# Expert layers in units of two tiles, first layer as three products of rounded halves

### What is the reference?

```python
x = x + xattn(ctx, ctx, layernorm(x), mask, W_merge, b_merge)   # 32 batches of 128 rows, width 128
h = layernorm(x).reshape(-1, 128)                                # 4096 rows, float32
logits = h @ router_w + router_b                                 # 8 experts
max_prob, max_ind = max and argmax of softmax(logits, axis=1)
for e in range(8):
    a, g = split(h @ w1[e], 2, axis=1)                           # w1[e]: 128 x 1024
    y = silu(a) * g @ w2[e]                                      # w2[e]: 512 x 128
    out = where((max_ind == e)[:, None], y, out)
x = x + (out * max_prob).reshape(x.shape)
```

### Which lines change?

Two tiles of one expert form a pair (256 rows). A pair's weights `wexp` and its transposed rows are each split into a part rounded to float32r (`whi`, `hthi`, by ScalarE) and the remainder (`wlo`, `htlo`, by VectorE). The first layer of a pair is, for each of eight column blocks, three products of 256 moving columns: hi*hi, lo*hi, hi*lo. The second layer stays float32. An expert's odd tile stays a single in float32. Up to 19 pairs come first, the first seven behind branches (the unused ones of these are skipped), then up to 8 singles behind branches. The rows' normalisation moves from VectorE to ScalarE, with the shift computed on GpSimd. The chain that builds the lists is rewritten for units.

```diff
+NP = TILES // 2
+NS = E
+PMIN = (TOKENS // P - NS) // 2
+OPT = NP - PMIN
+UNITS = NP + NS
+TPAD = 2 * NP + NS
...
+        hg = sb("hg", [P, 2, 2, D])
         ht = sb("ht", [P, 2, P])
+        hthi = sb("hthi", [P, 2, 2 * P], F32R)
+        htlo = sb("htlo", [P, 2, 2 * P], F32R)
+        whi = sb("whi", [P, NH, 2 * F], F32R)
+        wlo = sb("wlo", [P, NH, 2 * F], F32R)
         sa = sb("sa", [P, 2, F])
-        u = sb("u", [P, 2, F])
+        u = sb("u", [P, 2, 2 * F])
...
+        def where_used(eng, used, u, part, skip):
+
+
+            pairs, singles = used
+            if u < 0 or u >= UNITS:
                 return
-            with eng.If(used > t):
-                step(t - ahead, TILES)
-                last_steps(eng, step, ahead, used, t + 1)
-                eng.wait_ge(v_te, 2)
-            with eng.Else():
-                for k in range(t - ahead, t + 2):
-                    step(k, t)
+            if u < OPT:
+                with eng.If(pairs > NP - 1 - u):
+                    part(u)
+                if skip is not None:
+                    with eng.Else():
+                        skip(u)
+            elif u < NP:
+                part(u)
+            else:
+                with eng.If(singles > u - NP):
+                    part(u)
...
+            def load_expert(u):
+
+                if u >= NW:
+                    if is_pair(u - NW):
+                        sp.wait_ge(v_wlo, u - NW + 1)
+                    else:
+                        sp.wait_ge(p_gate, banks_before(u - NW + 1))
+                e = sp.value_load(unit_expert[0:1, u:u + 1], min_val=0, max_val=E - 1)
+                loaded, _ = expert_loaded(u)
+                sp.dma_start(wexp[:, u % NW, :], w1s[:, bass.ds(e * (2 * F), 2 * F)]).then_inc(loaded, 16)
...
+                pool.tensor_scalar(x1[:, GB * g:GB * g + GB, SHIFT], x1[:, GB * g:GB * g + GB, MEAN], -1.0, None, ALU.mult).then_inc(g_neg, 1)
...
+            def gather(u):
+
+                loaded, count = rows_loaded(u)
+                each = 16 * len(tiles_of(u))
+                if count > each:
+                    pool.wait_ge(loaded, count - each)
+                for t in tiles_of(u):
+                    pool.indirect_dma_start(rows[:, t, :], None, x1_rows,
+                                            bass.IndirectOffsetOnAxis(gather_at[:, t:t + 1], 0)).then_inc(loaded, 16)
...
+            used = load_units(pool)
+            pool.wait_ge(v_gat, 1)
+            pool.wait_ge(s_rows, 16 * NG)
+            pool.wait_ge(v_sca, 1)
+            for u in range(NP):
+                where_used(pool, used, u, gather, None)
+                where_used(pool, used, u - AHEAD, scatter, None)
+                if OPT < u <= OPT + NS:
+                    where_used(pool, used, NP + u - OPT - 1, gather, None)
+            for u in range(NP - AHEAD, NP):
+                scatter(u)
+                if u == NP - 1:
+                    for v in range(OPT):
+                        where_used(pool, used, v, landed, None)
+            pool.wait_ge(g_out, 32 * PMIN)
+            last_singles(0)
...
+            def scale_rows(u):
+
+                odd = u % 2
+                act.wait_ge(*rows_loaded(u))
+                if u >= 2:
+                    act.wait_ge(p_ht, u - 1)
+                for i, t in enumerate(tiles_of(u)):
+                    row = rows[:, t, :]
+                    last = act.activation(hg[:, odd, i, :], row[:, 0:D], ACT.Identity, bias=row[:, SHIFT:SHIFT + 1], scale=row[:, RSTD:RSTD + 1])
+                last.then_inc(a_hg, 1)
...
+            def copy_input(u):
+
+                odd = u % 2
+                act.wait_ge(p_ht, u + 1)
+                if u >= 2:
+                    act.wait_ge(p_gate, banks_before(u - 1))
+                if is_pair(u):
+                    act.activation(hthi[:, odd, :], ps_ht[odd][:, 0:2 * P], ACT.Copy).then_inc(a_ht, 1)
+                else:
+                    act.activation(ht[:, odd, :], ps_ht[odd][:, 0:P], ACT.Copy).then_inc(a_ht, 1)
...
+            def weights_hi(u):
+
+                if is_pair(u):
+                    act.wait_ge(*expert_loaded(u))
+                    if u >= NH:
+                        act.wait_ge(p_gate, banks_before(u - NH + 1))
+                    act.activation(whi[:, u % NH, :], wexp[:, u % NW, :], ACT.Copy).then_inc(a_whi, 1)
...
+            for k in range(-2, UNITS):
+                where_used(act, used, k, silu(0), no_silu)
+                if k + 2 < NP:
+                    where_used(act, used, k + 2, weights_hi, no_hi)
+                if k < NP:
+                    where_used(act, used, k, silu(1), no_silu)
+                where_used(act, used, k + 1, copy_input, no_input)
+                where_used(act, used, k + 2, scale_rows, no_scale)
...
+            mark(dve.tensor_scalar(quot[:, 0, :], tok[:], -0.5, 0.5 / P, ALU.add, ALU.mult))
+            c_quot = mark(dve.tensor_scalar(quot[:, 1, :], tok[:], P / 2 - 0.5, 1.0 / P, ALU.add, ALU.mult))
...
+            c_units = mark(dve.tensor_scalar(units[:, :, 0:E], quot[:], ROUND, ROUND, ALU.add, ALU.subtract))
...
+            def gate(i):
+                def part(u):
+                    odd = u % 2
+                    if is_pair(u):
+                        dve.wait_ge(p_gate, 2 * u + i + 1)
+                        dve.wait_ge(a_sa, 2 * u + i + 1)
+                        bank_no = i
+                    elif i == 0:
+                        dve.wait_ge(p_gate, banks_before(u + 1))
+                        dve.wait_ge(a_sa, banks_before(u + 1))
+                        bank_no = odd
+                    else:
+                        return
+                    if u >= 2:
+                        dve.wait_ge(p_y, u - 1)
+                    dve.tensor_tensor(u_all[:, odd, i * F:(i + 1) * F], ps_gate[bank_no][:, :], sa[:, bank_no, :], ALU.mult).then_inc(v_u, 1)
+                return part
...
+            def input_lo(u):
+
+                if is_pair(u):
+                    odd = u % 2
+                    dve.wait_ge(a_ht, u + 1)
+                    if u >= 2:
+                        dve.wait_ge(p_gate, banks_before(u - 1))
+                    dve.tensor_tensor(htlo[:, odd, :], ps_ht[odd][:, 0:2 * P], hthi[:, odd, :].bitcast(F32), ALU.subtract).then_inc(v_htlo, 1)
...
+            def weights_lo(u):
+
+                if is_pair(u):
+                    dve.wait_ge(a_whi, u + 1)
+                    if u >= NH:
+                        dve.wait_ge(p_gate, banks_before(u - NH + 1))
+                    dve.tensor_tensor(wlo[:, u % NH, :], wexp[:, u % NW, :], whi[:, u % NH, :].bitcast(F32), ALU.subtract).then_inc(v_wlo, 1)
...
+            for k in range(-2, UNITS + 2):
+                where_used(dve, used, k - 2, result, no_result)
+                where_used(dve, used, k, gate(0), no_gate)
+                if k < NP:
+                    where_used(dve, used, k, gate(1), no_gate)
+                if k + 1 < NP:
+                    where_used(dve, used, k + 1, input_lo, no_input_lo)
+                if k + 2 < NP:
+                    where_used(dve, used, k + 2, weights_lo, no_lo)
...
-            keep_clock(16, bank[3])
-            pe.wait_ge(v_te, 1)
+            keep_clock(4, bank[3])
...
+            def first_layer(n):
+                odd = n % 2
+                if is_pair(n):
+
+                    pe.wait_ge(v_htlo, n + 1)
+                    pe.wait_ge(v_wlo, n + 1)
+                    hi, lo = whi[:, n % NH, :], wlo[:, n % NH, :]
+                    for i in range(2):
+                        if n >= 1:
+                            pe.wait_ge(v_u, 2 * (n - 1) + i + 1)
+                        for ps, c0, full in ((ps_a[i], 2 * i, p_a), (ps_gate[i], FC + 2 * i, p_gate)):
+                            for c in range(2):
+                                cols = slice((c0 + c) * P, (c0 + c + 1) * P)
+                                to = ps[:, c * 2 * P:(c + 1) * 2 * P]
+                                pe.matmul(to, hi[:, cols], hthi[:, odd, :], start=True, stop=False)
+                                pe.matmul(to, lo[:, cols], hthi[:, odd, :], start=False, stop=False)
+                                last = pe.matmul(to, hi[:, cols], htlo[:, odd, :], start=False, stop=True)
+                            last.then_inc(full, 1)
+                else:
+                    pe.wait_ge(*expert_loaded(n))
+                    pe.wait_ge(a_ht, n + 1)
+                    pe.wait_ge(v_u, max(banks_before(n - 1), banks_before(NP)))
+                    for ps, c0, full in ((ps_a[odd], 0, p_a), (ps_gate[odd], FC, p_gate)):
+                        for c in range(FC):
+                            last = pe.matmul(ps[:, c * P:(c + 1) * P], wexp[:, n % NW, (c0 + c) * P:(c0 + c + 1) * P], ht[:, odd, :],
+                                             start=True, stop=True)
+                        last.then_inc(full, 1)
+
+            def no_first(n):
+                keep_clock(1, bank[3])
```

(245 more changed lines are left out.)

187 lines of the change are left out of this document (97 added, 90 removed).

### Where does the old version spend its time?

How to read it: one execution, slowest core, us unless ns; L and a number is a source line. 1 busy time by engine, 2 the same in 40 slices (tenths; PEclk the granted TensorE clock), 3 DMA queues, 4 the chain that set the end, 5 groups by cost and what they waited for, 6 DMA issues and landing times.

```text
span 178.9 us, 4029 instructions
## 1 busy us (share of the span) xinstructions
PE 158.4 (89%) x1208; PEld 141.7 (79%) x1208; DVE 100.1 (56%) x368; ACT 63.4 (35%) x176; POOL 95.0 (53%) x114
## 2 busy tenths in 40 slices
PE   0894998888899569989999999999999999999980
PEld 0684997776573329359999999999999999999970
DVE  1286599988867895125545445454454544634430
ACT  2236988775510042014232332323323223233210
POOL 0335627775435000576776777767776677542432
PEclk9999699999999996599999999999999999999998
DMA  5999999823030500775756767567676676754001
GB/s 163 263 302 299 321 380 429 375 114 118 9 121 0 221 22 5 268 277 178 275 195 253 242 211 283 199 234 258 202 283 205 230 256 203 281 225 176 28 19 32
DMA packets 12217, 36.49 MB, mean 204 GB/s; under 512 B 2613, under 2 KB 3008, under 8 KB 11553
## 3 DMA queue, kind: packets, MB, share of 16 engines
q1 hardware_dynamic: 10018, 31.80, 47.3%
q0 software_dynamic: 2176, 4.40, 10.3%
HBM read 14.10 MB, written 4.39 MB: 103 GB/s over the span
## 4 chain that ended last, share of the span: by engine, by line
PE 64%; DVE 14%; issue 5%; ACT 5%; DMA 4%; SPq 4%; POOL 2%; DVEq 0%; ACTq 0%; POOLq 0%
PE banks L910 34%; PE banks L921 16%; ACT prob L424 4%; DMA xs<-in_x 4%; PE banks L834 4%; DVE bn L532 3%; PE banks L879 3%; PE banks L892 2%; PE banks L812 2%; PE banks L825 2%; DVE x L537 1%; DVE banks L503 1%; DVE bn L482 1%; POOL out_rows L365 1%; POOL att L341 1%
## 5 line engine op out<-in xcount | busy, mean ns | idle before, releaser
L910 PE MATMUL banks<-ht,wexp 128*128 128x128 f32 x544 | 66.4, 275 | 0.6 <-ACT ht L462 0.6
L910 PEld LDWEIGHTS banks<-ht,wexp 128*128 128x128 f32 x544 | 63.4, 192 | 1.0 <-issue 1.0
L365 POOL DMA_INDIRECT out_rows<-rows,scatter_at x34 | 34.2, 1005 | 25.9 <-issue 13.4
L358 POOL DMA_INDIRECT rows<-x_rows,gather_at x34 | 33.1, 974 | 25.2 <-DVE gather_at L735 15.2
L756 DVE TENSOR_TENSOR u<-banks,sa 128x512 f32<-128x512 f32 x34 | 23.5, 692 | 40.1 <-PE banks L910 39.1
L921 PE MATMUL banks<-w2s,u 128*128 x272 | 36.0, 275 | 0.2 <-issue 0.2
L921 PEld LDWEIGHTS banks<-w2s,u 128*128 128x128 f32 x272 | 33.1, 192 | 0.4 <-issue 0.4
L467 ACT ACTIVATE sa<-banks 128x512 f32<-128x512 f32 x34 | 20.3, 597 | 21.8 <-PE banks L910 21.8
L462 ACT ACTIVATE ht<-banks 128x128 f32<-128x128 f32 x34 | 9.4, 277 | 52.0 <-PE banks L892 52.0
L834 PE MATMUL banks<-numbers 128*128 128x512 bf16 x78 | 19.6, 406 | 0.0
L749 DVE TENSOR_SCALAR hg<-rows 128x128 f32<-128x128 f32 x34 | 14.2, 418 | 6.7 <-DMA rows<-x_rows,gather_at 6.0
(11 more groups left out here) (93 smaller groups left out, 160.1 us busy)
## 6 DMA issues: line engine op xcount, KB each, us to landing
wexp<-w1s SPq DMA_DIRECT2D x34, 512.0 KB, 3.5
w1s<-in_w SPq DMA_DIRECT2D x4, 1024.0 KB, 15.0
x_rows<-x SPq DMA_DIRECT2D x8, 264.0 KB, 2.3
xs<-in_x SPq DMA_DIRECT2D x8, 256.0 KB, 7.5
w2s<-in_w SPq DMA_DIRECT2D x1, 2048.0 KB, 23.3
ctxt<-in_ctx_t SPq DMA_DIRECT2D x4, 308.0 KB, 7.3
ctxk<-in_ctx_k SPq DMA_DIRECT2D x4, 308.0 KB
rows<-x_rows,gather_at POOLq DMA_INDIRECT x34, 2.9
```

The lines of the kernel that those rows point to most:

```text
L358: pool.indirect_dma_start(rows[:, i, :], None, x1_rows, bass.IndirectOffsetOnAxis(gather_at[:, i:i + 1], 0)).then_inc(g_rows[i % NQ], 16)
L365: pool.indirect_dma_start(out, bass.IndirectOffsetOnAxis(scatter_at[:, i:i + 1], 0), rows[:, i, 0:D], None, bounds_check=TOKENS - 1, oob_i ...
L910: last = pe.matmul(ps[:, c % FC * P:(c % FC + 1) * P], wexp[:, k % NW, c * P:(c + 1) * P], ht[:, odd, :], start=True, stop=True)
```

### How long did it take before?

| what | value |
|---|---|
| time, median of 3 runs | 179.7 us (179.54 to 179.99) |
| the profiled execution, its own time | 181.08 us |
| its span | 178.9 us |
| mean granted TensorE clock | 0.968 of full |
| busy: TensorE products / weight loads | 158.4 / 141.7 us |
| busy: VectorE / ScalarE / GpSimd | 100.1 / 63.4 / 95.0 us |
| chain that ended last: TensorE / VectorE | 64% / 14% |

### What was expected?

TensorE was taken to bound the expert stage, GpSimd close behind. TensorE's 11.3 us saving, less 1.24 us for the first unit's second gather, its longer chain, and 1 to 2 us, left 8 to 10: 170.5 us, range 163 to 181.

### Did it help?

Change in run time: +5.2%.

The changed kernel took 189.88 us (188.16 to 190.28, 4 runs) against 179.84: a ratio of 1.052, 95% interval 1.044 to 1.061. Times here are medians of all runs, and ratios compare the means of the fast runs, since a few runs were slower. It is 10 us slower, where 170.5 was predicted. Its profiled execution took 190.28 us, with a span of 188.5.

What follows compares the result with a forecast made beforehand.

Steps and rivals of the forecast that it cites:

- The 9 us of gain that had been forecast: Whole kernel: net 8 to 10 us less, after the start's costs, giving 170.5 us; chance of faster 0.80.
- TensorE's arithmetic: Expert stage: a pair takes 2.68 + 2.15 = 4.83 us instead of 5.58, rounded products priced at the bf16 rate.
- The split in 15 pairs and 4 singles: Expert stage: the 34 tiles estimated as 15 pairs and 4 singles, 72.5 + 11.2 = 83.6 us on TensorE.
- GpSimd's total: Gathers and scatters, 34 of both: 87.7 us, 5.2 a pair; from first gather at 72.8 us, ending at 163.4 before branches.
- load on VectorE alone: Splitting 1024 weight columns: two multiplications at 0.69 us; VectorE's work fills about 4 us of a pair and fits.
- The start: Before the first unit: two gathers, 1.24 us more, and a longer input chain; skipped units and branches, 1 to 2 us.
- The strongest way to the other side: TensorE: rounded product at half bf16 rate, pair 7.5 us, about 210 us in all; slower by any cause had chance 0.16.
- The 11.3 expected: TensorE's expert stage: 83.6 us against 94.9, so 11.3 us less before anything is given back.

### Why was the prediction wrong?

The main cause: the rows reached ScalarE too late. GpSimd issues all indirect DMAs in one order in which the scatter of unit u-4 follows the gather of unit u. A scatter waits for a result, and every later gather waits behind it. The lead in rows was the old one, four pairs for eight tiles, but the first scatter could start only 21.4 us after the first gather, where it had been 11.9. With nothing changed but that distance, eight units instead of four, the kernel took 179.94 us instead of 189.88. That is the whole loss of 10 us. The 9 us of gain that had been forecast went another way: TensorE did gain 8, and a longer start and end took them (last paragraph of this section).

Point by point:

- **TensorE's arithmetic: right.** A pair was put at 4.83 us against 5.58 for two tiles, with the rounded products priced like bf16 ones, 0.112 us for 256 columns. Wherever rows were in time, a pair took 4.88 us, with products starting 0.12 us apart. The split in 15 pairs and 4 singles was right too. For the float32 side the Trainium skill, "FP8 and Floating Point Precision", section "TensorE Precision Notes", says that true FP32 takes four passes, of high and low parts. The traces agree roughly: 0.215 us for 128 float32 columns and 0.112 for 256 of bf16, 3.8 times as much for a column.
- **GpSimd's total: seen, and used wrongly. This is the step that failed.** The prediction added 34 gathers and 34 scatters to 87.7 us, ran them on from the first gather without a pause, and concluded that GpSimd and TensorE "end close together". But the stream has a pause built in: after five pairs' gathers GpSimd stood 8.85 us for the first result. After that it was the pace, and not TensorE: a pair needs two gathers and two scatters, 5.2 us, more than TensorE's 4.88, so the lost lead could never be made up, and four rounds also held a single's gather and lasted 7.2 to 7.5 us. The instructions were also longer than the 1.29 us on average that had been read: 1.41 us each from 97 to 165 us, and 1.46 in the kernel with distance eight, since many take up to 2 us. The traces tie this to the new subtraction of weights (`wlo`, 1.2 us of VectorE per pair), which the prediction weighed as load on VectorE alone: in the changed kernel the eight instructions above 1.1 us in that stretch all started while it ran and ended 0.81 to 0.90 us after it, and in the kernel before, which has no such subtraction, none but the first took more than 1.05. No run moved the subtraction, so this rests on timing alone. That GpSimd was the limit is shown from both sides: removing 28.6 us of TensorE's products gave 4.0 us, and moving four gathers (5.2 us) behind the pairs' gave 5.5 us.
- **The wait's reach: missed.** The normalisation moved to ScalarE, where it precedes the next silu in order. ScalarE waited 29.9 us for rows between 90 and 164 us, and each wait held back the silu of a unit whose own rows had come a round earlier. Before the change no wait for a gather shows in that stretch. How much less the late rows would have cost with the normalisation left on VectorE was not tried.
- **The start: a term sized too small.** Two gathers for the first unit, a longer list chain and branches were put at 1.24 us plus 1 to 2 (11.3 less these is 8.1 to 9.1 us of net gain, a little narrower than the 8 to 10 that were stated). From the first list product to the first first-layer product it became 7.0 us longer, 24.88 against 17.92: 2.6 until `gather_at` was written, 1.7 more from there to the first gather, and 2.7 from the first gather to the first product (second gather, two-row scaling, split). Of the 1.7, a new wait for `scatter_at` explains 0.3; the branches of four skipped units lie in the rest, and no run isolated them.
- **The clock: missed, and not cured by filler.** TensorE idled 4.6 us before the first unit's rows, and the first pair's 24 products ran at a granted clock of 0.50, that is 1.2 GHz, 0.21 us each and not 0.12: 2.2 us. With distance eight and 16 filler products, whose results nobody reads, instead of 4 the time was the same, 180.31 against 179.94 us, since 3.65 us of idle still lay between the filler and the first transposes.
- **The strongest way to the other side was the wrong one.** It named a rounded product at half the bf16 rate, about 210 us. The kernel did get slower, but by a wait.

With distance eight the forecast's sum can be checked: TensorE's stage took 87.66 us in place of 95.99, which is 8.3 less. The 11.3 expected, less 1.7 for the first pair (4.6 us for its 24 products in place of 2.9), 0.9 of waiting ahead of the second and 0.8 for 4.88 in place of 4.83, make 7.9; the other 0.4 is not assigned. From the first list product to the stage it was 7.35 us longer, where 2.2 to 3.2 had been allowed, and 0.9 came from the part ahead. The end was 1.7 longer, for which the forecast had nothing: GpSimd, without a pause since its first gather, ended the pairs' scatters only 2.6 us before TensorE's last product ended, stood 2.2 us until they had landed, and then had all four singles' scatters to issue. In sum that is 0.2 us less, the span of before. So the rounded pairs earn 8 us in this kernel, and start and end spend them; of the kernels that do the whole work only distance twelve came out ahead of the one before, by 0.5% (interval 0.1 to 1.0).

### What carries over to other kernels?

When an engine gets faster, redo the sum for every engine that feeds it per unit of work, and then follow the feeder's order of instructions, not only its total: a store that waits for a result and stands ahead of a load makes the load wait too. A lead counted in units should cover the same span of time when units grow or get quicker, and a feeder slower than its consumer needs its whole deficit gathered in advance. Ask also whether new work on one engine goes with longer instructions on another: the subtraction fitted into VectorE's free time, but with distance eight GpSimd's instruction was 0.2 to 1.0 us longer in 14 of 15 pairs. An instruction that waits for data of a later unit does not belong ahead of work of the present one on an in-order engine.

### What did the runs show of the hardware?

- Products of float32r with 256 moving columns start 0.12 us apart at full clock, near the 0.112 of bf16, with a weight load of 128 by 128 for each.
- An indirect DMA of 128 rows occupies GpSimd for 0.95 to 1.02 us and 0.30 to the next, and 6 of the 48 in the saturated stretch took 1.7 to 2.1 us. Over the changed kernel and the six variants of it, every one of the 83 that started at least 0.04 us into VectorE's `wlo` subtraction, whose two inputs lie in SBUF, ended 0.81 to 0.99 us after it; of the others none but each kernel's first took more than 1.02 us. The Trainium skill, "DMA: Bandwidth & Descriptors", section "Anatomy of one DMA — SWDGE (gpsimd) path", calls descriptor generation small and puts most of a DMA's fixed cost in its completion. In this kernel many are issued, and what set the pace was the time on the issuing engine, 1.3 us per indirect DMA and 5.2 us a pair; for indirect DMAs the measurement decides.
- The rounding copy of 1024 columns took ScalarE 1.05 us and the remainder VectorE 1.22, both without a gap in TensorE's work at distance eight.
